# Column sums from one product, and a down projection that runs four chunks behind

### What does this kernel compute?

```python
def _layernorm(x, axis=-1, eps=1e-05): ...
# cross attention on _layernorm(x) and ctx (32 heads, 8 key/value heads of 128, rotary), projected by Wo
x = x + _L0_xattn_ref(_layernorm(x), ctx, ctx, pos, mask, Wq, Wk, Wv, Wo)

def _L0_ffn_ref(x, U1, V1, U2, V2, b1, b2):      # HIDDEN 512, INTER 1376, RANK 128
    P = jnp.einsum('bsh,hr->bsr', x, U1)
    H = jnp.einsum('bsr,rf->bsf', P, V1) + b1
    gate, up = (H[..., :INTER], H[..., INTER:])
    act = jax.nn.silu(gate) * up
    Z = jnp.einsum('bsi,ir->bsr', act, U2)
    out = jnp.einsum('bsr,rh->bsh', Z, V2) + b2
    return out

x = x + _L0_ffn_ref(_layernorm(x), U1, V1, U2, V2, b1, b2)
```

### What was edited?

GpSimd adds the four chunks of U1, first two pairs and then their sums, in scratch that the mask and later `y` also use, and TensorE makes the column sums in one product. In the feed-forward loop the down product follows four chunks behind instead of three; `gated` has four buffers and `acted` five. The banks of gate and up stay at three.

```diff
+LAG = 4
+        pair, rows_sum = y[:, 0:2 * P].rearrange("p (c r) -> p c r", c=2), y[:, 2 * P:3 * P]
-        gated, acted = sb("gated", [P, INNER, P]), sb("acted", [P, INNER, P])
+        gated, acted = sb("gated", [P, LAG, P]), sb("acted", [P, LAG + 1, P])
...
# GpSimd
             for s in range(NG):
+                if s == NG - 1:
+                    pool.wait_ge(u1_in, 16)
+                    nc.gpsimd.tensor_tensor(pair[:], u1[:, 0:2], u1[:, 2:4], ALU.add).then_inc(pair_ok, 1)
+                    pool.wait_ge(pair_ok, 1)
+                    nc.gpsimd.tensor_tensor(rows_sum[:], pair[:, 0], pair[:, 1], ALU.add).then_inc(chunks_ok, 1)
                 softmax(s)
...
# ScalarE
-                if c >= INNER:
-                    act.wait_ge(act_ok, c - INNER + 1)
+                if c >= LAG:
+                    act.wait_ge(act_ok, c - LAG + 1)
-                nc.scalar.activation(gated[0:r, c % INNER], GATE[c % INNER][0:r, 0:P], ACT.Silu,
+                nc.scalar.activation(gated[0:r, c % LAG], GATE[c % INNER][0:r, 0:P], ACT.Silu,
...
# VectorE
-                if c >= INNER:
-                    dve.wait_ge(z_used, c - INNER + 1)
+                if c > LAG:
+                    dve.wait_ge(z_used, c - LAG)
...
# TensorE
             def column_sums():
-                pe.wait_ge(u1_in, 16)
+                pe.wait_ge(chunks_ok, 1)
                 pe.wait_ge(sm_masked, NG)
-                for c in range(EC):
-                    ins = nc.tensor.matmul(SB[:, 0:P], ones[:], u1[:, c, :], start=c == 0, stop=c == EC - 1)
-                ins.then_inc(csum_full, 1)
+                nc.tensor.matmul(SB[:, 0:P], ones[:], rows_sum[:], start=True, stop=True).then_inc(csum_full, 1)
...
-                if c >= INNER:
-                    down(c - INNER)
-            for c in range(CH - INNER, CH):
+                if c >= LAG:
+                    down(c - LAG)
+            for c in range(CH - LAG, CH):
                 down(c)
```

More of the change, by code:

```diff
@@ L163, in xattn_ffn @@
         ones_ok, means_ok, rstd_ok, dev_full = (sem(n) for n in ("ones_ok", "means_ok", "rstd_ok", "dev_full"))
+        pair_ok, chunks_ok = sem("pair_ok"), sem("chunks_ok")
         csum_full, csum_ok = sem("csum_full"), sem("csum_ok")
@@ L564, in _ @@
                 dve.wait_ge(silu_ok, c + 1)
-                if c >= INNER:
-                    dve.wait_ge(z_used, c - INNER + 1)
+                if c > LAG:
+                    dve.wait_ge(z_used, c - LAG)
                 bias = b1c[0:r, 1, c:c + 1] if c < CH - 1 else b1t[0:r, 1:2]
-                nc.vector.scalar_tensor_tensor(acted[0:r, c % INNER], UPB[c % INNER][0:r, 0:P], bias,
-                                               gated[0:r, c % INNER], ALU.add, ALU.mult).then_inc(act_ok, 1)
+                nc.vector.scalar_tensor_tensor(acted[0:r, c % (LAG + 1)], UPB[c % INNER][0:r, 0:P], bias,
+                                               gated[0:r, c % LAG], ALU.add, ALU.mult).then_inc(act_ok, 1)
             dve.wait_ge(yb_ok, 1)
@@ L766, in down @@
                 pe.wait_ge(act_ok, c + 1)
-                nc.tensor.matmul(ZB[:, 0:P], u2[0:r, c, :], acted[0:r, c % INNER], start=c == 0,
+                nc.tensor.matmul(ZB[:, 0:P], u2[0:r, c, :], acted[0:r, c % (LAG + 1)], start=c == 0,
                                  stop=c == CH - 1).then_inc(z_used, 1)
```

### What did one profiled run look like?

The page is one execution under the profiler, slowest core; times in us unless marked ns, Lnnn a source line. Parts: engine busy times, 40 slices in busy tenths (PEclk is TensorE's granted clock), DMA queues, the critical chain, the costliest instruction groups (busy, mean ns, idle before and its releaser), DMA issues.

```text
span 107.4 us, 1582 instructions; the slowest of 8 cores (106.3 to 107.4 us)
## 1 busy us (share of the span) xinstructions
PE 99.2 (92%) x520; PEld 74.0 (69%) x520; DVE 75.1 (70%) x127; ACT 67.7 (63%) x153; POOL 28.4 (26%) x28
## 2 busy tenths in 40 slices
PE   6978976989979999999999999999999999999980
PEld 6952422656738786668868768688686779899940
DVE  0037124755996998999999999957985975746521
ACT  5014143329669569999978969698997170656510
POOL 3013000484098603407350415240502000040000
PEclk9999999999999999999999999999999999999999
DMA  2598999999999999999999968204999920000002
GB/s 35 187 310 297 356 327 326 346 327 333 348 345 330 333 357 327 342 324 308 308 311 314 269 262 281 110 6 137 316 268 302 369 82 0 0 6 3 0 0 98
DMA packets 6615, 24.96 MB, mean 232 GB/s; under 512 B 1104, under 2 KB 1584, under 8 KB 4432
## 3 DMA queue, kind: packets, MB, share of 16 engines
q1 hardware_dynamic: 6416, 24.74, 70.5%
q0 software_dynamic: 48, 0.13, 0.4%
q10 hardware_dynamic: 144, 0.00, 0.1%
HBM read 24.60 MB, written 0.26 MB: 232 GB/s over the span
## 4 chain that ended last, share of the span: by engine, by line
PE 67%; DMA 11%; SPq 10%; DVE 4%; POOL 2%; issue 2%; ACT 1%; DVEq 0%
PE YB L594 22%; PE QB L594 17%; DMA raw<-wk_d 11%; SPq L219 8%; PE SB L635 6%; PE OB L658 5%; PE TQ L621 4%; PE OB L767 2%; POOL rot L254 2%; PE QB L774 2%; PE TP L645 2%; DVE wl L421 2%; PE OB L684 1%; DVE t L421 1%; PE SB L750 1%
## 5 line engine op out<-in xcount | busy, mean ns | idle before, releaser
L421 DVE TENSOR_TENSOR wl<-raw,wh 128x1024 fp32r<-128x1024 f32 (+1 forms) x33 | 38.3, 1196 | 4.4 <-ACT wh L290 4.4
L290 ACT ACTIVATE wh<-raw 128x1024 fp32r<-128x1024 f32 (+1 forms) x33 | 31.9, 1002 | 7.0 <-DMA raw<-first_d 3.4
L254 POOL TENSOR_TENSOR rot<-t 128x512 f32<-128x512 f32 x10 | 15.0, 1504 | 22.4 <-DVE t L421 22.4
L264 POOL TENSOR_TENSOR probs<-probs,rinv 128x256 f32<-128x256 f32 x8 | 8.9, 1110 | 26.7 <-DVE rinv L516 26.7
L594 PE MATMUL YB<-wh,oh 128*128 128x512 f32 x28 | 12.1, 431 | 0.0
L360 ACT ACTIVATE probs<-sm,rmax 128x64 f32<-128x64 f32 x32 | 10.7, 339 | 1.2 <-DVE rmax L511 1.1
L594 PE MATMUL QB<-wh,xh 128*128 128x512 f32 x24 | 11.1, 461 | 0.5 <-DVE wl L421 0.5
L421 DVE TENSOR_TENSOR t<-QB,rope 128x512 f32<-128x512 f32 x16 | 10.2, 681 | 1.6 <-PE QB L594 1.5
L594 PE MATMUL YB<-wh,ol 128*128 128x512 f32 x28 | 11.1, 396 | 0.0
L594 PE MATMUL YB<-wl,oh 128*128 128x512 f32 x28 | 11.1, 395 | 0.0
L594 PE MATMUL QB<-wh,xl 128*128 128x512 f32 x24 | 9.5, 395 | 0.0
(11 more groups left out here) (116 smaller groups left out, 166.8 us busy)
## 6 DMA issues: line engine op xcount, KB each, us to landing
raw<-wo_d SPq DMA_DIRECT2D x8, 1024.0 KB, 7.8
raw<-wq_d SPq DMA_DIRECT2D x6, 1024.0 KB, 14.3
raw<-first_d SPq DMA_DIRECT2D x16, 256.0 KB, 8.4
v<-v_d SPq DMA_DIRECT2D x1, 1376.0 KB, 11.0
raw<-wk_d SPq DMA_DIRECT2D x1, 1024.0 KB, 12.3
raw<-wv_d SPq DMA_DIRECT2D x1, 1024.0 KB, 17.4
u<-u_d SPq DMA_DIRECT2D x1, 640.0 KB, 11.0
cf<-ctxT_d SPq DMA_DIRECT2D x1, 256.0 KB, 4.5
```

The lines of the kernel that those rows point to most:

```text
L254: nc.gpsimd.tensor_tensor(rot[:, r % 2], t1[:, r % 2], t2[:, r % 2], ALU.add).then_inc(rot_ok, 1)
L264: nc.gpsimd.tensor_tensor(columns(g), columns(g), per_row(rinv, g), ALU.mult).then_inc(sm_ok, 1)
L290: return nc.scalar.activation(dst, src, ACT.Copy)
L421: return nc.vector.tensor_tensor(o, a, b, op)
```

### How fast was the old version?

| what | us |
|---|---|
| median of 3 runs | 109.28 (109.03 to 109.38) |
| the profiled execution, its own time | 109.16 |
| its span, slowest core (5) | 107.4 |
| spans of the eight cores | 106.3 to 107.4 |
| TensorE busy | 99.2 (92%) |
| VectorE, ScalarE, GpSimd busy | 75.1, 67.7, 28.4 |
| chain that ended last, share of TensorE | 67% of the span |
| feed-forward loop on the chain: one 128x128 product | 0.22 |
| last low part of an attention output on VectorE | 87.13 to 87.82 |
| first product of the last output projection | 88.60 |

### What did the forecast say?

The prediction took TensorE to bound both changed places, at 0.22 us a product; 0.67 us from the column sums and 0.34 us from the loop take 109.28 to 108.27 us. It predicted 108.3 us, range 107.9 to 108.8.

### Faster or slower?

The kernel now needs 1.0% less time.

| | before | after |
|---|---|---|
| median, same comparison (23 runs each) | 109.70 us | 108.58 us |
| ratio, 95% interval | | 0.9898 (0.9874 to 0.9922) |
| the profiled execution, its own time | 109.16 us | 108.53 us |
| its span, slowest core (5) | 107.4 us | 106.7 us |
| TensorE busy, matrix instructions | 99.2 us, 520 | 98.5 us, 514 |

The account below looks back on a forecast made before the run.

Parts of the forecast that it names:

- The main cause, three products fewer in the queue that sets the end: Column sums on TensorE's chain: one product of 0.22 us replaces four of 0.89 us, so 0.67 us comes off.
- The last output projection comes just behind VectorE's low part; the slack is used up, not overdrawn: Last output projection on TensorE: it comes at 87.9 us, just after VectorE's low part ends at 87.8 us.
- The adds on GpSimd cost nothing: Two adds before the last softmax division: 0.9 to 2.2 us, done by 80.3 to 81.6 us, without delaying TensorE.
- The end of the loop, 0.34 us: Feed-forward loop: five buffers remove the last multiply's wait, four products cover SiLU and multiply; 0.34 us comes off.
- The sum: Whole kernel: 0.67 us from the column sums plus 0.34 us from the loop, 1.01 us, 109.28 to 108.27 us.
- The strongest way to lose: Late weights and GpSimd adds of 1.5 us each delay the last attention product over 1 us: 109.4 us; slower, chance 0.03.

### Why was the prediction right, and which of its terms were off?

**The main cause, three products fewer in the queue that sets the end: right.** Of the 0.93 to 0.98 us by which the stretch from the column sums to ScalarE's copy of Z became shorter, 0.62 to 0.66 us come from these products and 0.31 us from the loop. From the column sums to the last output projection TensorE had work without a gap (84.02 to 88.76 us on the chain of core 5 before), and what follows waits for it, so a product that is taken out is time taken out. The four column-sum products took 0.89 us on the chain and the one that is left 0.22. With this part of the change alone the stretch fell from 19.15 us to 18.49 to 18.58. The device time agrees, at 0.9957 of that before, but its interval (0.9915 to 0.9999) nearly reaches 1, so that the trace is the stronger evidence.

**"The last output projection comes just behind VectorE's low part; the slack is used up, not overdrawn": the limit was named rightly, but it was overdrawn, at a cost of up to 0.05 us.** The prediction compared the end of the low part with the first product of the projection. What waits for the low part is the load of that product's weights, which stood 0.23 us ahead of the product (88.37 and 88.60 us). The low part and that load on core 5, first before and then after the change:

```profile
87.13 0.69 DVE L421 TENSOR_TENSOR ol<-OB,oh 128x512 fp32r<-128x512 f32 x1
88.37 0.19 PEld L594 LDWEIGHTS QB<-wh,oh 128*128 128x128 f32 x1
```

```profile
87.42 0.68 DVE L431 TENSOR_TENSOR ol<-OB,oh 128x512 fp32r<-128x512 f32 x1
88.17 0.19 PEld L604 LDWEIGHTS QB<-wh,oh 128*128 128x128 f32 x1 [0.21 <-issue]
```

Before, the load came 0.55 us after the low part had ended. Now it comes 0.07 to 0.08 us after it, on every core, and has waited 0.21 us. The view names no releaser for this gap, but the kernel's code waits for the low part at just this place. The products still running hide most of the wait: the projection took 2.85 us on the chain before, on all cores, and 2.86 us on three and 2.90 us on five cores after. So in the changed kernel the sums bring 0.62 to 0.66 us and not 0.67. That VectorE is the next limit was shown by leaving the last sums product out as well: on six of the eight cores the freed 0.22 us came back as a longer projection (3.06 to 3.09 us), and what follows it came no earlier.

**The adds on GpSimd cost nothing: right.** The prediction estimated 0.9 to 2.2 us for the two adds. They took 1.19 us of work on core 5 (0.73 + 0.46) and 2.25 us on core 7 (0.74 + 1.51), ended 1.8 us and 0.85 us before the last division began, and the division waited for VectorE on every core.

**The end of the loop, 0.34 us: measured 0.31, but the prediction put the wait for a free buffer first, and that was the smaller part.** Before, the last multiply waited until a down product freed its buffer, and started 0.18 us after its SiLU had ended (102.06 us on core 5). With the additional buffers alone, and the down product still three chunks behind, it started 0.09 us after its SiLU, and the stretch fell by 0.08 to 0.10 us only: without the wait for the buffer the multiply is held by the SiLU. With the down product four chunks behind as well the stretch fell by 0.31 us. So about 0.22 us, one product, come from the order once the buffers are there: the last up product is issued one product earlier, and one more down product covers the SiLU and the multiply. The order without the buffers was not run. Nothing in the loop waited because of the change: behind the first product (0.49 us) the chain of core 5 has a product every 0.22 us up to the last down products, as before.

**The sum.** The prediction added 0.67 and 0.34 to 1.01 us; the stretch gave 0.93 to 0.98 us in the profiled executions, and the medians 1.12 us (109.70 - 108.58), with an interval of the ratio that stands for 0.86 to 1.38 us. The stretch lies inside it. The runs show no cause for the remaining 0.14 to 0.19 us, and the interval asks for none. The time itself, 108.58 us, is 0.31 us above the 108.27 of the sum: the prediction started from three runs with a median of 109.28 us, and 23 runs gave 109.70. So the base was 0.42 us too low, and a difference of the medians 0.11 us above the sum made up for a part of it, which was luck.

**The strongest way to lose did not come.** The prediction feared that U1 lands late and that slowed adds on GpSimd hold up the last division by over 1 us. On core 5 the first add started behind U1's landing at 79.49 us, against about 79.3 reckoned; on every core the last division ended at least 0.69 us before its transpose on TensorE (core 7: 82.70 and 83.39 us).

### What carries over to other kernels?

Where one engine's in-order queue is full up to the end, work that another, idle engine can do ahead of time is worth its full time in that queue, until the next engine's in-order work becomes the limit. Find that slack first, since the product beyond it brought nothing, and measure it at the instruction that waits: here the weight load, which had 0.55 us behind VectorE's last low part, and not the product behind it. In a pipeline of chunks the lag of the last stage, the number of chunks that it follows behind, decides how much work is left to cover the latency of the last chunk. More buffers without more lag remove the wait that the chain names and bring little of the gain (0.08 to 0.10 of 0.31 us here).

### What did the runs show of the hardware?

A GpSimd operation that reads SBUF takes very different times, by whether VectorE is in a split with two SBUF inputs. GpSimd's and VectorE's timelines in the changed kernel, core 0:

```profile
77.18 0.74 POOL L281 TENSOR_TENSOR y<-u 128x256 f32<-128x256 f32 x1
78.00 1.32 POOL L283 TENSOR_TENSOR y<-y 128x128 f32<-128x128 f32 x1
```

```profile
77.23 1.77 DVE L431 TENSOR_TENSOR wl<-raw,wh 128x1024 fp32r<-128x1024 f32 x1
...
79.73 1.22 DVE L431 TENSOR_TENSOR wl<-raw,wh 128x1024 fp32r<-128x1024 f32 x1
```

The first add started just ahead of the split and ran at its free time, 0.74 us; the split took 1.77 us instead of 1.22. The second add started inside that split and took 1.32 us, against 0.46 on core 5, where VectorE was in its mask and maximum: it ends 0.32 us after the split. Each was held by whichever had started first. The Trainium skill says so in SBUF — State Buffer, "Who interferes with whom": a VectorE instruction with two SBUF inputs contends with a GpSimd instruction that reads SBUF, since its second input comes through the read interface that the two share, and issue order decides who blocks. These rows agree (1.77 for 1.22 us, and 1.32 for 0.46 us). It cost no time on TensorE's chain here: on core 0 the late split pushed the last mask, and ScalarE's exponential waited 0.15 us for the maximum, but the division still ended at 82.19 us, 1.2 us before its transpose on TensorE (83.35).

Free of VectorE, 128 more columns cost GpSimd's add 0.27 us (0.73 for 256 columns, 0.46 for 128), or 2.1 ns a column. The Trainium skill gives about 2.6 cycles an element at 1.2 GHz for a two-input operation (GPSIMD Engine Reference, "3.1 Elementwise — side-by-side cycle accounting"). By that figure a column would be an estimated 2.2 ns; the rows agree within 5%.
